# Spreading the first row of B by transposes in a selective-scan block, with scans ahead of gates and two gate tiles ahead in place of three

**Profile.** The page is one execution under the profiler, slowest core; times in us unless marked ns, Lnnn a source line. Parts: engine busy times, 40 slices in busy tenths (PEclk is TensorE's granted clock), DMA queues, the critical chain, the costliest instruction groups (busy, mean ns, idle before and its releaser), DMA issues.

```text
span 1141.4 us, 12271 instructions
## 1 busy us (share of the span) xinstructions
PE 1097.4 (96%) x4302; PEld 579.6 (51%) x4302; DVE 933.0 (82%) x741; ACT 671.6 (59%) x850; POOL 741.7 (65%) x406
## 2 busy tenths in 40 slices
PE   5999998999999999999999999999999999999998
PEld 3444455555445555554443335555554555555543
DVE  3897898999999999996314459999999999999820
ACT  3224576777657777773123257777776577777410
POOL 2000698999658999990410038999994799999311
PEclk9999999999999999999999999999999999999999
DMA  7663469999943999998611143999997289999941
GB/s 238 221 213 140 131 159 229 238 231 224 204 170 114 241 238 255 213 201 283 228 37 37 36 119 93 249 231 240 238 202 221 83 206 251 247 231 198 278 181 40
DMA packets 62449, 216.48 MB, mean 190 GB/s; under 512 B 6794, under 2 KB 6922, under 8 KB 61876
## 3 DMA queue, kind: packets, MB, share of 16 engines
q0 software_dynamic: 16128, 88.09, 39.3%
q1 hardware_dynamic: 44676, 121.93, 31.7%
q10 hardware_dynamic: 1584, 5.68, 1.2%
HBM read 104.61 MB, written 22.98 MB: 112 GB/s over the span
## 4 chain that ended last, share of the span: by engine, by line
POOL 42%; issue 27%; PE 17%; DVE 9%; DMA 4%; ACT 1%; POOLq 0%; DVEq 0%; SPq 0%
POOL ub L636 36%; PE psM L1110 8%; DVE hb L1287 6%; POOL yT L646 5%; PE psM L1050 4%; DMA yT<-yc 2%; PE psM L893 2%; DMA bn<-ss_rows_scratch 2%; DVE th L1137 1%; PE psA L995 1%; PE psT L1006 1%; DVE xc L1278 0%; DVE xc L1258 0%; DVE st L1144 0%; DMA yT<-x_dram 0%
## 5 line engine op out<-in xcount | busy, mean ns | idle before, releaser
L636 POOL TENSOR_TENSOR ub<-dtx,bn 128x1024 f32<-128x1024 f32 x256 | 653.6, 2615 | 256.6 <-DMA bn<-ss_rows_scratch 211.5
L1287 DVE TENSOR_TENSOR_SCAN hb<-psA,ub 128x1024 f32<-128x1024 f32 x256 | 581.4, 2280 | 31.0 <-POOL ub L636 28.2
L750 ACT ACTIVATE psA<-dt,cc 128x1024 f32<-128x1024 f32 x256 | 285.9, 1119 | 168.2 <-DVE hb L1287 166.6
L893 PE MATMUL psM<-xnT,w_ts 128*126 128x512 f32 x704 | 327.7, 594 | 5.1 <-DVE th L1137 3.4
L1025 PEld LDWEIGHTS psT<-ident,hb 128*128 128x128 f32 x1920 | 218.7, 141 | 172.4 <-issue 70.2
L1025 PE MATMUL psT<-ident,hb 128*128 128x128 f32 x1920 | 265.7, 276 | 18.0 <-DVE hb L1287 7.6
L771 ACT ACTIVATE yc<-psT,ssm 128x512 f32<-128x512 f32 x336 | 216.3, 676 | 15.0 <-PE psT L1025 9.2
L893 PEld LDWEIGHTS psM<-xnT,w_ts 128*126 128x126 f32 x704 | 121.1, 188 | 113.7 <-issue 109.9
L1050 PE MATMUL psM<-w_dn,hid 126*128 126x512 f32 x352 | 163.3, 594 | 0.0
L646 POOL DMA_DIRECT2D yT<-yc x112 | 110.8, 989 | 8.8 <-ACT yc L771 5.4
L861 PE MATMUL psA<-xnT,w_ts 128*128 128x512 f32 x256 | 114.8, 599 | 0.0
(11 more groups left out here) (87 smaller groups left out, 610.0 us busy)
## 6 DMA issues: line engine op xcount, KB each, us to landing
yT<-yc POOLq DMA_DIRECT2D x112, 768.0 KB, 8.2
bn<-ss_rows_scratch SPq DMA_DIRECT2D x68, 512.0 KB, 5.8
w_ts<-w_gu_scratch SPq DMA_DIRECT2D x44, 504.0 KB, 5.1
w_ts<-w_in_dram SPq DMA_DIRECT2D x32, 256.0 KB, 5.1
hb<-z_scratch SPq DMA_DIRECT2D x16, 512.0 KB, 8.2
z_scratch<-hid SPq DMA_DIRECT2D x28, 256.0 KB, 6.5
w_gu_scratch<-hid ACTq DMA_DIRECT2D x11, 504.0 KB, 4.6
yT<-x_dram SPq DMA_DIRECT2D x8, 512.0 KB, 8.9
```

Source lines behind the costliest of these rows:

```text
L636: pool.tensor_tensor(ub[:, i % 2, :], dtx[:, i, :], bn[:, t, :], ALU.mult).then_inc(s_u, 1)
L750: act.activation(psA[:, i % 2, :], dt[:, i, :], ACT.Exp, scale=negA[:, h * DH + i, bass.ds(n, 1)]).then_inc(s_a, 1)
L893: mm = pe.matmul(psM[0:IM, gu, :], w_ts[:, t, at:at + IM], xnT[:, k, h * CH:(h + 1) * CH], start=(k == 0), stop=(k == HK - 1))
L1287: dve.tensor_tensor_scan(hb[:, t * DH + i, :], psA[:, i % 2, :], ub[:, i % 2, :], 0.0, ALU.mult, ALU.add).then_inc(s_scan, 1)
```

**Timings so far.**

| | value |
|---|---|
| time, median of 3 runs | 1143.55 us (1141.25 to 1145.71) |
| span of the profiled execution | 1141.4 us |
| PE busy | 1097.4 us (96%) |
| DVE busy | 933.0 us (82%) |
| POOL busy | 741.7 us (65%) |
| ACT busy | 671.6 us (59%) |
| granted TensorE clock | full speed in all slices |

**Reference program.**

```python
xc  = silu(conv(x))
ssm = xc @ x_proj_w.T                    # 32 columns for dt, 16 for B, 16 for C
dt_r, Bm, Cm = rmsnorm of the three parts
dt  = softplus(dt_r @ dt_proj_w + dt_bias)
# for each state n, along the tokens t:
h[n] = exp(dt * A[n]) * h[n] + dt * Bm[n] * xc
y    = sum over n of h[n] * Cm[n]
y    = (y + D * xc) * silu(z);   s = y @ out_proj_w
g = q(xn, gate); u = q(xn, up); f = q(silu(g) * u, down)
return x + s * silu(f)
```

**Modification.** In the first half of each batch the column of `ssm` that holds row 0 of B is broadcast along the free axis and turned by eight transposes into PSUM, so that all 128 partitions hold the row (`spread_b`); VectorE copies it to `bn[:, 0, :]`, and the load through DRAM falls away. The turning of all rows of B and C (`turn_b_rows`) moves behind the last dt product, its copy behind the first `drive`. VectorE's first scans move ahead of the gate work beside them. In first halves two gate tiles, not three, come ahead of the first turning, so that one more tile (8 steps) is dealt out over the first 60 quarters (`TURNED` 131, not 123); SyncE's loads of B come earlier in its order.

```diff
-FILL = 3
+FILL = [2, 3]
...
-TURNED = [123, 127]
+TURNED = [131, 127]
...
-SP_ORDER = [[("z", 0, 0), ("z", 0, 1), ("G", 2), ("G", 3), ("G", 4), ("B", 2), ("Z", 1), ("B", 3), ("G", 5), ("B", 4),
-             ("G", 6), ("z", 1, 0), ("B", 5), ("z", 1, 1), ("Z", 2), ("B", 6), ("G", 7), ("B", 7), ("G", 8), ("B", 8),
-             ("z", 2, 0), ("z", 2, 1), ("G", 9), ("B", 9), ("Z", 3), ("B", 10), ("B", 11), ("G", 10), ("B", 12)] + SP_END,
+SP_ORDER = [[("z", 0, 0), ("z", 0, 1), ("G", 2), ("G", 3), ("B", 2), ("B", 3), ("G", 4), ("B", 4), ("Z", 1), ("B", 5),
+             ("G", 5), ("z", 1, 0), ("B", 6), ("G", 6), ("z", 1, 1), ("B", 7), ("Z", 2), ("B", 8), ("G", 7), ("z", 2, 0),
+             ("G", 8), ("z", 2, 1), ("B", 9), ("G", 9), ("B", 10), ("Z", 3), ("B", 11), ("G", 10), ("B", 12)] + SP_END,
...
                     if h == 0:
-                        load_b(0, 0)
                         load_b(1, 1)
...
-                    pool.wait_ge(s_B[0], b_loads(b, h, 0))
+                    if h == 0:
+                        pool.wait_ge(s_b0c, b + 1)
+                    else:
+                        pool.wait_ge(s_B[0], b_loads(b, h, 0))
...
                     ahead(0)
                     decay(0, 2)
+                    if h == 0:
+                        decay(0, 3)
                     ahead(1)
-                    decay(0, 3)
                     if h:
-                        decay(1, 0)
-                    ahead(2)
-                    if h == 0:
-                        decay(1, 0)
+                        decay(0, 3)
+                    decay(1, 0)
+                    if h:
+                        ahead(2)
...
+                def spread_b():
+
+                    pe.wait_ge(s_sn, 2 * b + 1)
+                    for a in range(TB):
+                        mm = pe.transpose(psT[:, a // JD, a % JD * P:(a % JD + 1) * P],
+                                          ssm[:, a, R:R + 1].to_broadcast([P, P]), ident[:, :])
+                    mm.then_inc(s_b0, 1)
+
                 def turn_b_rows():
 
                     pe.wait_ge(s_sn, 2 * b + 2)
+                    pe.wait_ge(s_b0c, b + 1)
...
                         dt_proj(0, 1)
-                        turn_b_rows()
+                        spread_b()
                         for i in range(2, DH):
                             dt_proj(0, i)
+                        turn_b_rows()
...
-                    for n in range(1 + h, FILL):
+                    for n in range(1 + h, FILL[h]):
                         ahead(n)
...
                     if h == 0:
+                        dve.wait_ge(s_b0, b + 1)
+                        dve.tensor_copy(bn[:, 0, :], psT_row).then_inc(s_b0c, 1)
+                        drive(0, 0)
                         dve.wait_ge(s_bt, b + 1)
                         dve.tensor_copy(ssB, psT_row[0:2 * NS, :]).then_inc(s_bc, 1)
-                        for i in range(DH):
+                        for i in range(1, DH):
                             drive(0, i)
+                        scan(0, 0, 0)
                         silu_gate(0, 0)
+                        scan(0, 0, 1)
                         dve.wait_ge(s_out, b * (TB * 16) + 16)
                         if b == 0:
                             for t in range(QD):
                                 dve.wait_ge(s_wst[t], stored(t))
                         hidden(0, 0)
-                        scan(0, 0, 0)
-                        scan(0, 0, 1)
+                        scan(0, 0, 2)
                         silu_gate(1, 1)
-                        scan(0, 0, 2)
-                        hidden(1, 1)
+                        dve.wait_ge(s_bst, 48 * b + 48)
                         scan(0, 0, 3)
-                        silu_gate(2, 0)
...
                         if p == 0:
-                            hidden(FILL - 1, (FILL - 1) % 2)
+                            hidden(FILL[h] - 1, (FILL[h] - 1) % 2)
```

More of the change, by code:

```diff
@@ L67 @@
 LATE_PARTS = [("z", i, c) for i in range(DH) for c in range(2)] + DOWN
-STEPS = [[(kind, i, s) for kind, i in tiles[FILL:] for s in range(2 * HK)] + [("d", j, s) for j in range(CH // P)
-                                                                            for s in range(IT)] for tiles in TILES]
+STEPS = [[(kind, i, s) for kind, i in TILES[h][FILL[h]:] for s in range(2 * HK)] + [("d", j, s) for j in range(CH // P)
+                                                                            for s in range(IT)] for h in range(HALVES)]
 W_USES = DB + len(TILES[0]) + len(TILES[1])
@@ L293, in build @@
         s_B = [sem("s_B0"), sem("s_B1")]
+        s_b0 = sem("s_b0_spread")
+        s_b0c = sem("s_b0_copied")
         s_u = sem("s_u")
@@ L411, in lr_bank, with b_loads @@
             return psM[:, 1, :] if part == 0 else psT[:, part - 1, :]
-        def b_loads(b, h, pair):
-            return b * (16 * HALVES * NS // 2) + (16 * (h * NS // 2 + 1)) + pair * 16
+        def b_loads(b, h, n):
+            count = (b * HALVES + h) * NS // 2 + n // 2 + 1
+            return 16 * (count - b - 1 if n % 2 == 0 else count)
         def stored(t):
@@ L650, in _ @@
                     for n in range(1, NS):
-                        pool.wait_ge(s_B[n % 2], b_loads(b, h, n // 2))
+                        pool.wait_ge(s_B[n % 2], b_loads(b, h, n))
                         for i in range(DH):
```

**Effect.** The edit cost 0.66% of the run time.

| | before | after |
|---|---|---|
| time, median of 7 runs each | 1143.54 us | 1152.01 us (1145.13 to 1154.57) |
| ratio after / before | | 1.0066, 95% interval 1.0049 to 1.0083 |
| span of the profiled execution | 1141.4 us | 1151.1 us |

The kernel became slower by 0.7%. From the page of the kernel after: the span, two engines, TensorE's granted clock, and the group of gate and up products, which had 5.1 us of idle time ahead of it before, 3.4 us of them put down to VectorE.

What follows compares the result with a forecast made beforehand. In the stage nothing was loose: over 153 us TensorE was busy 148.9, VectorE 147.1, GpSimd 149.7. The sum 2 x (-3.3 + 3) - 2, some 2 to 3 us less, gave 1141 us, range 1134 to 1149.

Steps and rivals of the forecast that it cites:

- the first turning: End of each first half's start: to start near 131.4 us, not 134.7, so 3.3 us earlier, with one gate tile less done.
- The first input: GpSimd's start of a first half: with transposes replacing the DRAM round trip, to start about 114.5 us, 5.5 us earlier.
- The first scan: VectorE in a first half: behind a 1.2 us copy and 4.6 us of products, to start near 120 instead of 122.4.
- the 7.1 us of the tile that moved among the turnings: Stage of a first half: TensorE has perhaps 4 us idle over all 60 quarters, so some 3 us must stretch it.
- The earlier loads of rows of B: Batch 0: loading B earlier may take away a wait of 3.0 us; the sum counts 2 us less.
- Scans ahead of gates: VectorE's order in first halves: to keep about 1.5 to 2 us of the first scan's earlier start.
- The strongest way to a slower end: Stage: TensorE's idle time is pipeline drain, all 7.1 us stretch it; 7.6 us, 1151 us; slower overall had chance 0.12.

**Why the prediction was wrong.**

The forecast was 1141 us, 2.5 us less than before; the change made the kernel slower, ratio 1.0066 (1.0049 to 1.0083), and outside the forecast's range. Some words first: the first turning is where TensorE begins to turn the results of a half; the stage is the time from it to VectorE's product of the last state by C; the passage is the time from there to the first turning of the second half. Over both batches the forecast had 6.6 us less up to the first turnings, 4 us more in the stages and nothing at the passages. In the profiled executions it was 1.3 us less, 7.8 us more and 3.6 us more. Two causes were shown by runs.

The first is late weights. In the new order of SyncE's loads the weights of gate tile 7 go out right behind row 8 of B, which can't be issued before GpSimd has freed its buffer. They landed 13.6 us after their issue in batch 0, and TensorE stood 4.0 us for them there and 3.4 us in batch 1. With only these two loads exchanged the weights went out 1.3 us sooner and landed 5.5 us after their issue, the ratio to the kernel before fell from 1.0066 to 1.0024 (1.0011 to 1.0037), and the stage went from 173.8 and 172.9 us to 169.0 and 168.7 us. So this is 0.4% of the time, over half of what was lost.

The second is VectorE and GpSimd in each other's way. Row 0 of B from PSUM lets GpSimd start its inputs while VectorE still makes its products from two operands in SBUF. Three of these then take 6.31 us instead of 3.5 us. At the passage to the second half the two engines meet as well. In the kernel before, GpSimd's first input started 0.28 and 0.01 us behind a VectorE operation there, and GpSimd was the one that waited. In the changed kernel it started 0.74 and 0.25 us ahead, VectorE waited, and the passage took 1.8 us longer in each batch; so it was in all twelve passages traced in which GpSimd started first, by 0.04 to 0.88 us. In a kernel with the spread of row 0 alone (the old order of loads, gates ahead of scans, three gate tiles ahead) VectorE also made the first gate late, so that TensorE stood 2.2 us and the first turning came 2.2 and 2.1 us later than before; that kernel had a ratio of 1.0055 (1.0034 to 1.0076). With GpSimd's first input of each half held until the four products were made, the same kernel had 0.9982 (0.9972 to 0.9992): 0.7% of the time less, for one wait. The Trainium skill, "SBUF — State Buffer", section "SBUF: two separate sides", says that a VectorE operation with two SBUF inputs and a GpSimd operation that reads SBUF take a shared pair of ports in turns, each for its whole length, and the other is blocked. The trace agrees: operations of 1.2 us took 3.38 us beside an input of 2.35 us.

The two causes can't be added up: the changed kernel has its first turning some 2.7 us sooner than the kernel with the spread alone, which the other parts of the change give. Why GpSimd starts sooner at the passage is open. The row of B that it waits for was issued at the same point in all kernels, 4.7 us behind VectorE's product by C, but landed 4.9 and 5.4 us later in the changed kernel, and 5.9 and 5.6 us later in the kernel before.

Point by point:

- The first input was to start about 114.5 us. It did, at 114.60.
- The first scan was to start near 120 us, the fourth to end near 131.2 us, and the first turning to start at 131.4 instead of 134.7 us. This step failed, and it is the largest miss in the sum (5.3 us over both batches). VectorE's work ahead of the scan was added up at the durations that it had alone. The first scan started at 122.37 us (122.46 before), VectorE then waited 1.0 us for a gate that TensorE did late, the fourth scan ended near 134.1 us, and the first turning came at 134.17 us. That is 0.55 us gained where 3.3 us were counted on. Without the overlap it was hardly better. With the changed kernel's first input of each batch held behind the products, these took 3.47 us again, but VectorE then waited 2.58 us for the input, and the first scan came only 0.2 us sooner. With the spread alone and GpSimd held in both halves, the first turning came 0.3 to 0.4 us sooner than in the kernel before (all counted from the same reduction).
- Of the 7.1 us of the tile that moved among the turnings, 3 us were to stretch the stage. This was wrong in its cause. TensorE's idle share was taken for its room. With the weights on time the stage of 131 steps took 169.0 and 168.7 us, against 168.5 us in both batches for 123 steps in the kernel with the spread alone, and 167.8 us in batch 1 of the kernel before. So the 7.1 us of work cost 0.2 to 1 us. What stretched the stage was the late load, which the sum had no term for.
- The earlier loads of rows of B were to take away a wait of 3.0 us. The wait was gone. But it had stood in batch 0 alone, and the kernel with the spread alone has the old order of loads, and there it was gone as well (0.8 us left, a stage of 168.5 us against 171.1), so the new order can't be given the credit.
- The passage between the halves had no term in the sum, since no instruction of it was changed. It cost 3.6 us over both batches, in every variant except the one in which GpSimd was held at the passage too.
- Scans ahead of gates were counted as a gain. They left TensorE idle for 4.4 us ahead of its second gate tile, and then that tile took 8.6 us instead of 7.1. With three tiles ahead and the old order of loads this put the first turning 7 us later than before, and the kernel at a ratio of 1.0114 (1.009 to 1.0138), beside 1.0055 with gates ahead of scans. What this order costs or gains with two tiles ahead was not measured alone.
- The strongest way to a slower end was put at 1151 us, near the 1152.01 us measured, but by a mechanism that did not occur: the steps did fit. That the numbers agree is luck.

The old order of loads was no remedy: with it and two gate tiles ahead the kernel took 1257.97 us, since SyncE waited for room for weights ahead of rows of B, and GpSimd waited for these rows for up to 10.4 us at a time. The changed kernel with both causes taken away at once was not tried.

**What to carry to other kernels.**

An engine that gets its data earlier also works earlier beside its neighbours: before a wait is removed, look at what the others do in the time that it filled, and price their operations at what they take in company. Room on an engine is not its idle share alone: work moved into a full stage may fit, and what then fails is the load that had just enough time before. In a queue that works in order, a load that is needed first goes first, even where it would be issued only 0.4 us behind the other; and making GpSimd wait can be worth more than making it start sooner.

**What the runs showed of the hardware.**

- When GpSimd and VectorE meet, either can lose, and it is the one that starts second. In the kernel before, an input of GpSimd that started 0.28 us (batch 0) or 0.01 us (batch 1) behind a VectorE operation took 5.49 or 5.76 us instead of 2.35: it stood until three VectorE operations that followed each other without a gap were over. Where GpSimd started first, by 0.04 us at the least, two VectorE operations took 3.4 us each instead of 1.3 and 1.2. Scans, with one operand in PSUM, kept their 2.28 us beside GpSimd's inputs.
- In the changed kernel each pause of TensorE of 3.4 to 4.4 us in the two first halves came with a lower granted clock (0.83 in windows of 10 us, where it is 1.00 without the pause). Single 512-column matmuls of 592 ns took up to 1218 ns, which is the level of 1.2 GHz instead of 2.4 GHz. A tile of 16 matmuls took 8.6 to 9.9 us instead of 7.1. The Trainium skill, "TensorE: Matmul & The Clock Gate", section "What's actually happening", has the clock set by how busy TensorE has been; the traces agree in that each fall in these stages comes during a pause or within 1.4 us behind it. No fall came with the pauses of 2.2 us in the kernel with the spread alone.
- The weights of one tile, issued 0.4 us behind a row of B, landed 13.6 and 12.9 us after their issue in the changed kernel, and 10.6 and 14.3 us after it in a kernel that differs only in GpSimd's wait at the start of a batch. Issued ahead of that row they landed after 5.5 and 5.1 us. The runs of the changed kernel spread over 9.4 us; that they do so for this reason is likely, and was not shown.
